# Two of eight column sums moved ahead of a branch in an attention kernel

**Trace summary.** One profiled execution on the slowest core, in us unless ns is written; L12 is line 12 of the kernel. 1 busy time (PEld: TensorE's weight loads), 2 busy tenths in 40 slices (PEclk: granted clock), 3 DMA queues, 4 the chain that ended last, 5 costly groups with the idle time before them and its releaser, 6 DMA issues.

```text
span 421.6 us, 6718 instructions; the slowest of 8 cores (416.8 to 421.6 us)
## 1 busy us (share of the span) xinstructions
PE 391.8 (93%) x2114; PEld 190.9 (45%) x2114; DVE 345.6 (82%) x603; ACT 275.5 (65%) x619; POOL 115.6 (27%) x155
## 2 busy tenths in 40 slices
PE   5696999999999999999999999869999999999980
PEld 0132445445445455455554545324444445566650
DVE  4889667879989989999999999958787786558985
ACT  2767497787776877876968777846567675345510
POOL 3886322213122222222223131321222122033100
PEclk9988999999999999999999999989999999999986
DMA  8857322534435343535354444995797986955306
GB/s 239 222 88 128 76 51 50 89 63 70 81 60 90 56 85 61 100 52 100 63 88 77 76 80 70 162 163 101 134 141 127 124 158 113 249 95 103 62 0 200
DMA packets 59606, 43.71 MB, mean 104 GB/s; under 512 B 44913, under 2 KB 45233, under 8 KB 59570
## 3 DMA queue, kind: packets, MB, share of 16 engines
q0 software_dynamic: 13392, 24.39, 34.3%
q1 hardware_dynamic: 46178, 18.89, 21.6%
HBM read 6.43 MB, written 2.10 MB: 20 GB/s over the span
## 4 chain that ended last, share of the span: by engine, by line
PE 68%; DVE 12%; issue 7%; ACT 4%; DMA 4%; POOL 2%; SPq 2%; DVEq 0%; ACTq 0%; POOLq 0%
PE ps L1133 30%; PE ps L1158 24%; PE ps L1175 8%; DVE cacc L901 3%; DVE weight L921 3%; ACT e_ring L722 2%; DVE t_ring L864 2%; PE ps L1139 2%; DMA store<-xt 1%; DMA keep<-keep 1%; DVE store L1062 1%; POOL xTl L571 1%; DMA xl<-xTl 1%; ACT eh_ring L717 1%; SPq L473 1%
## 5 line engine op out<-in xcount | busy, mean ns | idle before, releaser
L583 POOL DMA_DIRECT2D zsum<-e_ring x93 | 81.2, 873 | 257.8 <-ACT e_ring L722 244.9
L864 DVE SCALAR_TENSOR_TENSOR t_ring<-ps,shift 128x512 f32<-128x512 f32 x104 | 71.5, 688 | 50.9 <-PE ps L1133 41.2
L1133 PE MATMUL ps<-xh 128*128 128x512 f16 (+3 forms) x288 | 105.5, 367 | 5.9 <-DMA xl<-xTl 3.6
L717 ACT ACTIVATE eh_ring<-t_ring 128x512 f16<-128x512 f32 x104 | 65.3, 628 | 63.1 <-DVE t_ring L864 45.6
L676 ACT ACTIVATE store<-ps,nbias 128x512 f32<-128x512 f32 x128 | 86.4, 677 | 30.4 <-DVE weight L921 29.0
L1133 PE MATMUL ps<-xh,xl 128*128 128x512 f16 (+3 forms) x288 | 105.4, 367 | 0.0
L1133 PE MATMUL ps<-xl,xh 128*128 128x512 f16 (+3 forms) x288 | 105.4, 367 | 0.0
L921 DVE SCALAR_TENSOR_TENSOR weight<-store,rz_row,weight 128x512 f32<-128x512 f32 x120 | 89.5, 746 | 0.8
L1158 PE MATMUL ps<-eh_ring,xTh 128*128 128x512 f16 x208 | 79.6, 383 | 1.3 <-DVE el_ring L872 1.3
L1158 PE MATMUL ps<-el_ring,xTh 128*128 128x512 f16 x208 | 79.8, 384 | 0.0
L1158 PE MATMUL ps<-eh_ring,xTl 128*128 128x512 f16 x208 | 79.6, 383 | 0.0
(11 more groups left out here) (118 smaller groups left out, 346.5 us busy)
## 6 DMA issues: line engine op xcount, KB each, us to landing
zsum<-e_ring POOLq DMA_DIRECT2D x93, 256.0 KB, 3.4
store<-xt SPq DMA_DIRECT2D x8, 512.0 KB, 8.7
store<-xq SPq DMA_DIRECT2D x4, 512.0 KB, 9.1
out<-store SPq DMA_DIRECT2D x7, 256.0 KB, 3.7
keep<-keep SPq DMA_TRANSPOSE x24, 3.6
out<-store SPq DMA_DIRECT2D x2, 128.0 KB, 2.6
xh<-xTh SPq DMA_TRANSPOSE x8, 3.3
xl<-xTl SPq DMA_TRANSPOSE x6, 3.1
```

Source lines behind the costliest of these rows:

```text
L583: nc.gpsimd.dma_start(zsum[:, z_copy[v], cols(tile.blk)], e_ring[:, v % E_SLOTS, :], accum_op=ALU.add).then_inc(z_added[v % E_SLOTS], 16)
L717: nc.scalar.activation(eh_ring[:, v % RING, :], t_ring[:, v % EXPONENTS, :], ACT.Exp).then_inc(eh_done, 1)
L864: nc.vector.scalar_tensor_tensor(t_ring[:, tile.v % EXPONENTS, :], ps[:, tile.bank, :], float(2.0 ** (-2 * XS)), shift[:, cols(tile.blk)], ...
L1133: last = nc.tensor.matmul(wide(ps[:, slot, new:]), a[:, tile.row, k, :], channels(c, k, tile.blk * TPB + len(kept), TPB - len(kept)), star ...
```

**Timings so far.**

| what | value |
| --- | --- |
| time, median of 3 runs | 423.77 us (423.53 to 426.18) |
| span of the profiled execution (its slowest core) | 421.6 us |
| that execution's cores | 416.8 to 421.6 us |
| TensorE busy | 391.8 us, 93% |
| VectorE busy | 345.6 us, 82% |
| ScalarE busy | 275.5 us, 65% |
| TensorE's waits between 40 and 400 us | 3.5 us for the DMA of `keep`, 1.5 us for ScalarE's `store`, 1.3 us for VectorE's `el_ring` |
| TensorE's granted clock, 0 to 20, 20 to 40, 40 to 60 us | 1.00, 0.86, 0.97 |
| VectorE busy, 140 to 180 and 220 to 260 us | 36.85 and 38.00 of 40 us |

**Reference program.**

```python
mu = jnp.mean(x, axis=1, keepdims=True)
var = jnp.var(x, axis=1, keepdims=True)
x_norm = (x - mu) * jax.lax.rsqrt(var + EPS)
x_flat = x_norm.reshape(B, C, H * W)
correlation = jnp.einsum('bcn,bcm->bnm', x_flat, x_flat)
attn = jax.nn.softmax(correlation, axis=-1)
context = jnp.einsum('bcm,bnm->bcn', x_flat, attn).reshape(B, C, H, W)
s = jnp.mean(context + x, axis=(2, 3))
h = jax.nn.relu(s @ w1.T + b1)
cw = jax.nn.sigmoid(h @ w2.T + b2)
out = x + gamma * (context * cw[:, :, None, None])
```

**Modification.** TensorE takes the column sums of block 6 ahead of the low parts' turn, and those of block 7 behind it, both ahead of the flag. Before, they stood between the score tiles at steps 4 and 7. ScalarE's copy of the result moves from the eighth tile to a place before the second cast of low parts.

```diff
@@ scalar @@
             high_transposed(2)
             act.wait_ge(par_in, 16 * 5)
             nc.scalar.mul(nb2[:], b2c[:], -1.0).then_inc(par_done, 1)
+            row_of_x()
             low(1)
@@ scalar, loop over tiles @@
                     if prepares(tile) and not by_dve(prepares(tile)):
                         high_transposed(prepares(tile))
-                    if tile.o == PER_GROUP // 2 - 1:
-                        row_of_x()
@@ tensor @@
             pe.wait_ge(consts, 7)
             pe.wait_ge(par_done, 1)
-            for i in range(NB - 2):
+            for i in range(NB - 1):
                 sums_x(i)
             turned_low(0)
+            sums_x(NB - 1).then_inc(xs_ps, 1)
             pe.wait_ge(vmin_done, 1)
@@ tensor, loop over steps @@
             for k in range(GROUP, TILES + LAG):
-                if k == 2 * GROUP:
-                    sums_x(NB - 2)
-                if k == 3 * GROUP + 1:
-                    sums_x(NB - 1).then_inc(xs_ps, 1)
                 if k < TILES:
                     scores(tiles[k])
```

**After the run.** The edit saved 0.57% of the run time.

The kernel with the change takes 421.70 us (median of 9 executions, 420.53 to 422.99) against 423.77 us before (median of 9, 423.06 to 426.18). The ratio is 0.9943, with a 95% interval from 0.9924 to 0.9961: faster by 0.6%. In the later comparisons some executions were disturbed (one die slow at a lower clock, up to 489 us): the ratios and the means of the spans leave them out, the medians given as times do not.

The account below looks back on a forecast made before the run. TensorE, almost without gaps from 36.7 us, was taken to bound the kernel; before that, a chain through the flag, VectorE, SyncE's DMAs and the low parts. 423.77 - 2.05 = 421.7 us, plus 0.2, gave 421.9 us, range 420.7 to 423.6.

Parts of the forecast that it names:

- 2.05 us for a set of four f32 matmuls: Block 7's column sums at 40.82 us, in TensorE's full stretch behind 36.7 us: moving them ahead of the flag saves 2.05 us.
- surcharge of 0.2 us: Behind 36.66 us: a longer gap before it may lengthen the stretch at the lower granted clock, adding 0.2 us.
- The x_row copy on ScalarE stands in slack at both places: On ScalarE, at the copy's old and new places: the copy has slack; no time was put on it.
- All that follows comes forward: On TensorE behind the set at 40.82 us: with that set gone, all later work starts earlier, saving 2.05 us.
- the set at 28.54 us brings nothing: On TensorE ahead of the 3.55 us low-parts wait: removing this 1.88 us set only starts the wait earlier, no gain.
- the flag does not move: Ahead of the flag: the transposed minimum ends near 21.0 us, VectorE takes it at 22.12 us, so no delay.
- The rival, sets at half speed ahead of the flag (424.5 us): Ahead of the flag: lower clock doubles 1.88 us a set, minimum 2.8 us late, 424.5 us; no separate chance given.

**Why the prediction hit the time and missed a cause.**

The time was forecast at 421.9 us (range 420.7 to 423.6, within 1% as the likeliest) and is 421.70 us. Its sum had one term, 2.05 us for a set of four f32 matmuls taken off TensorE's full stretch behind 36.7 us, and a surcharge of 0.2 us. One step of its argument was wrong, and the gain hangs on that step.

The main cause: the change moves two things that bring their time only together. One is the set of block 7, 1.88 to 2.05 us of TensorE. The other is the 0.56 us copy of the sums to x_row on ScalarE. The second context accumulation of TensorE writes the bank that holds the sums, and waits until the copy has read them. At its old place the copy is read out 23.2 to 23.6 us behind VectorE's flag, whichever place the sets have (read on every core where TensorE waited for it), and the ninth `t_ring` subtraction of VectorE, about 40 us behind the flag, came on none of these cores earlier than 39.0 us behind it; with the change it came after 37.94 us in the mean of the cores, before it after 40.02 us. With the copy put back alone the kernel took 424.28 us, no faster than before (ratio 1.0016, 0.9995 to 1.0036). With the set moved alone ahead of the flag it took 424.78 us, and TensorE waited 2.12 us for x_row in the mean of the cores, up to 3.8 us; behind the longest three of these waits the granted clock fell to its lower level, and these cores took 3.0 us longer than the others. With the set moved by one step only, into a wait for a DMA, and the copy two tiles earlier, it took 421.31 us, as good as the change.

- **"The x_row copy on ScalarE stands in slack at both places" was wrong.** At its old place it bounded TensorE. It stood there behind a cast for which ScalarE waits on VectorE (1.35 us on the same core), an exponential and another copy. In the trace of before, on core 5, it is read out at 46.0 us, and TensorE, with the set behind it, comes for the bank at 46.7 us: 0.7 us of slack, where 2.05 us were to be taken away.

  ```profile
  45.44 0.57 ACT L631 COPY x_row<-ps 1x512 f32<-1x512 f32 x1
  46.69 0.38 PE L1158 MATMUL ps<-eh_ring,xTh 128*128 128x512 f16 x1
  ```

  On core 3 TensorE already waited 1.9 us for it, on core 6 1.6 us. I had looked at ScalarE's idle time around the copy instead of at who waits for its result.
- **"All that follows comes forward" by 2.05 us held only because the copy moved as well.** From the flag to VectorE's ninth `t_ring` subtraction the cores took 2.08 us less, 40.02 to 37.94 us. The set's time is 1.88 to 2.05 us, and 0.49 us of waiting for x_row went too. Against that, 0.35 us of a new wait came in: on 5 of 8 cores TensorE is now early for the low parts at some 57 us (0.5 us on core 6). No term had either, and that they nearly cancel is luck. So is the agreement of the whole to 0.2 us: the interval of the ratio allows a gain of 1.7 to 3.2 us.
- **That the set at 28.54 us brings nothing was right.** Moved alone it left the kernel at 424.03 us against 423.8 us before, and in the trace after TensorE waits 1.32 us for low parts where it stood.
- **That the flag does not move was right.** In the means of the cores the turned low parts start 0.96 us later (18.20 to 19.16 us), the transposed minimum 1.19 us later (20.24 to 21.43 us), and the flag comes at 22.84 us instead of 22.92 us. With both sets left out the stretch from the flag to the ninth subtraction was 37.92 us against 37.94 us, and the mean span 417.88 us against 417.72 us: the early sets are free.
- **The surcharge of 0.2 us for the granted clock behind the resumption had the right size.** The time at the lower clock from 30 to 60 us rose from 3.0 to 3.4 us in the mean of the cores, which costs half of the difference. It was low there on 6 of 8 cores before and on all 8 after, behind a longer wait for the low parts on the two new ones (1.0 us before, 2.6 and 3.1 us after).
- **The rival, sets at half speed ahead of the flag (424.5 us), did not come.** The set at 20.10 us took 1.88 us, as at full clock.

**What to carry to other kernels.**

When work is moved off the engine that bounds a stretch, list what that engine waits for next, and compare when each of them is done now with when the engine will come: the slack is that difference, not the idle time of the engine that does the work. A PSUM bank lent for a side sum is handed back only when another engine has read it, and that short read, queued behind work of a third engine, can cost more than its own length: here the place of a 0.56 us copy was worth 1.2 us of a 40 us stretch with the set ahead of the flag, and 3.0 us with the set in the wait for the low parts, where the clock also fell on 5 of 8 cores. When a wait is found, ask which other engine's time it keeps: work moved off the waiting engine shortens the kernel only down to that. Read such waits on all cores: the slowest core of the profile had no wait for x_row, three others had.

**What the runs showed of the hardware that was not expected.**

A wait of TensorE can cost more than itself. In the kernel with block 7's set alone ahead of the flag, the wait of 3.77 us for x_row on core 3 was followed by matmuls spaced 0.43 us instead of 0.22 us. That core in two stretches of 10 us; the columns are the busy time of PE, PEld, DVE, ACT and POOL, then the granted clock, the DMA share and GB/s:

```profile
40.00:50.00 10.00, 6.23 (x21) 2.23 (x20) 8.76 (x16) 6.46 (x15) 6.00 (x10) 0.74 0.61 101
50.00:60.00 10.00, 10.00 (x44) 4.41 (x43) 4.35 (x6) 6.14 (x14) 1.79 (x3) 0.92 0.29 53
```

The granted clock is 0.74 in the ten us with the wait and 0.92 in the next, and the matmuls keep the spacing of the 1.2 GHz level from the resumption to some 51.7 us. The Trainium skill, "TensorE: Matmul & The Clock Gate", section "Wait — 56ns, not 53.3ns?", states start-to-start distances of 426.7 ns (lower clock) and 215.7 ns (full clock) for matmuls of 512 columns; the trace agrees, with 0.42 to 0.43 and 0.21 to 0.22 us.

The length of the wait alone did not decide it. In the kernel whose set of block 7 stood in the wait for the low parts, the clock fell behind waits for x_row of 2.7 to 4.0 us on five cores and stayed at its upper level behind waits of 2.5, 3.0 and 3.1 us on three.

Whether a core falls to the lower clock in a given wait differs from core to core. At some 275 to 281 us, in the wait for the folded DMA that all kernels have (2.3 to 3.5 us before), it fell on 2 of 8 cores in the trace of before and on 5 of 8 in that of after, on 36 of 64 in the eight traces together. In the mean of the cores the profiled execution after was 2.17 us ahead at the ninth subtraction (62.95 to 60.78 us) and 1.50 us at the end (419.15 to 417.65 us). Of the 0.67 us between, the three further falls make up some 0.6 us by an estimate from the granted clocks: 1.2 us more at the lower level between 260 and 300 us, at half speed. A difference of that kind between two single traces is no effect of the change; over all executions the mean span fell by 2.25 us.
